# Row maxima and bias carried in spare rows of queries and keys, in the context attentions of a four-block kernel

### Which function is being tuned?

```python
q = split_heads(layernorm(x) @ Wq.T + bq)        # 16 heads of 8
k = split_heads(ctx @ Wk.T + bk)                 # 77 rows
v = split_heads(ctx @ Wv.T + bv)
scores = einsum('bhqd,bhkd->bhqk', q, k)
scores = (scores * tau + delta[:, None, None, :]) / sqrt(8)
p = softmax(scores, axis=-1)
x = x + einsum('bhqk,bhkd->bhqd', p, v) @ Wo.T + bo
```

### What does the change do?

Queries and keys get two sets of 128 rows. In each group of 32 rows, set 0 holds heads 0 to 2, set 1 holds head 3. Rows 24 to 27 of a group carry the row maxima on the query side (keys: -1), row 28 carries a one on the query side and delta on the key side. The maxima are added into the queries by VectorE (`v_less`). `pick`, `mT`, `deltaB`, `dl3` and `Delta` go. The taps of the convolution (`p_early`) stand behind the first row bias on GpSimd.

```diff
@@ pe_start, pe_keys (new)
-        e.matmul(ps[:, 7, 0:B * L], w["Wk"], view(K.ctxT, "p b l -> p (b l)"), start=True, stop=True, ...)
+        self.pe_keys(e, 0)
         ... values ...
+        e.wait_ge(*s.at("keys", 1))
+        self.pe_keys(e, 1)
+    def pe_keys(self, e, n):
+        e.matmul(o, self.w["Wk"][:, 128 * n:128 * n + 128], view(K.ctxT, "p b l -> p (b l)"), start=True, stop=False, ...)
+        e.matmul(o, K.bias_rows[0:1], K.delta[0:1], start=False, stop=True, ...)
@@ tensor
-        self.pe_queries(e, 0)
+        self.pe_queries(e, 0, 0)
+        self.pe_queries(e, 0, 1)
...
             if batch:
-                self.pe_queries(e, q // 4 + 1)
+                self.pe_queries(e, q // 4 + 1, 0)
             if q < self.NQ:
                 self.pe_less(e, q)
+            if batch:
+                self.pe_queries(e, q // 4 + 1, 1)
@@ pe_score
-        for x in range(2):
-            e.matmul(K.ps[:, first + x, 0:4 * L], K.ones3[p, 0:128], view(K.dl3[p, b], ...), start=True, stop=False, ...)
-        for x in range(2):
-            last = e.matmul(K.ps[:, first + x, 0:4 * L], self.qT[p, b % 2, 128 * t:128 * t + 128],
-                            view(self.kz[p, b], "p h l -> p (h l)"), start=False, stop=True, ...)
+        for n, heads in enumerate((slice(0, 3), slice(3, 4))):
+            for x in range(2):
+                last = e.matmul(K.ps[:, first + x, cols], self.qT[p, n, b % 2, 128 * t:128 * t + 128],
+                                view(self.kz[p, b, heads], "p h l -> p (h l)"), start=True, stop=True, ...)
@@ pe_less
-                e.matmul(..., self.kz[p, b, i, :], self.qT[p, b % 2, cols], start=True, stop=False, ...)
-            for j in range(4):
-                last = e.matmul(..., K.pick[p, i, :], self.mT[w % 2][p, :], start=False, stop=True, ...)
+                last = e.matmul(..., self.kz[p, b, i, :], self.qT[p, i // 3, b % 2, cols], start=True, stop=True, ...)
@@ vector
+            if rd == 0 and w < self.NW:
+                self.v_less(e, w)
+    def v_less(self, e, w):
+        s, q = self.s, self.qT[:, :, w // 2 % 2, 256 * (w % 2):256 * (w % 2) + 256]
+        e.wait_ge(*s.at("max_turn", w + 1))
+        e.tensor_tensor(q, q, bc(self.K.ps[:, 7, 0:256], 1, 2), ALU.add).then_inc(s("max_cols"), 1)
@@ scalar
-        self.a_max(e, 0)
...
-                self.a_queries(e, q // 4 + 1)
+                self.a_queries(e, q // 4 + 1, 0)
             for j in range(4):
+                if batch and j == 2:
+                    self.a_queries(e, q // 4 + 1, 1)
...
-            if rd == 1 and ahead:
-                self.a_max(e, w + 1)
@@ gpsimd
-            if self.beside:
-                self.beside.p_early(e)
             self.p_start(e)
...
             e.tensor_tensor(X, X, bc(self.w["bo"], 1, 4), ALU.add).then_inc(s("row_bias"), 1)
+            if b == 0 and self.beside:
+                self.beside.p_early(e)
@@ Prologue.vector, v_start
-        self.delta.vector(e)
```

More of the change, by code:

```diff
@@ L119, in __init__ @@
         self.ones3 = words(64).bitcast(BF16)
-        self.hm4 = words(4)
+        self.heads = words(5)
         self.iota8 = words(E)
@@ L144, in __init__ @@
         self.ctxk = tile3(B, D)
-        self.pick = tile3(4, L)
-        self.deltaT = words(B)
-        self.dl3 = view(words(2 * 4 * L).bitcast(BF16), "p (a b c) -> p a b c", a=B, b=4)
+        self.bias_rows = words(128)
+        self.delta = words(B * L)
         self.xweights("0")
@@ L157, in __init__ @@
         self.late = self.base + 12288 + 14000
-        self.zeros = m.mem[:, self.late - 1024:self.late]
+        self.zeros = m.mem[:, self.late:self.late + 1024]
     def xweights(self, n):
         words = self.m.words
-        self.xw[n] = {k: words(128) for k in ("Wq", "Wk", "Wv", "Wo", "bv", "bo")}
-        self.xw[n].update({k: words(1) for k in ("bq", "bk")})
+        self.xw[n] = {k: words(128) for k in ("Wv", "Wo", "bv", "bo")}
+        self.xw[n].update({k: words(256) for k in ("Wq", "Wk")})
+        self.xw[n].update({k: words(2) for k in ("bq", "bk")})
     def chunk(self, b):
@@ L178, in load_xw, with load_bias @@
         e.dma_start(self.xw[n]["bo"], self.d[f"L{n}bo"][0].partition_broadcast(128)).then_inc(sem, 16)
+    def load_bias(self, e, sem):
+        e.dma_start(self.bias_rows[0:1], self.d["bias_rows"]).then_inc(sem, 16)
+        e.dma_start(self.delta[0:1], self.d["delta"].rearrange("(o b) l -> o (b l)", o=1)).then_inc(sem, 16)
     def load_l2(self, e, i):
@@ L289, in __init__ @@
         self.K = K
-        self.delta = Delta(K, "delta", K.late)
         self.ends = [(K.s["first_cleared"], 4), (K.s["tau_scaled"], 1)]
@@ L297, in sync @@
         e.dma_start(K.ctxT, d["ctxT"]).then_inc(first, 16)
-        e.dma_start(K.hm4, d["hm4"]).then_inc(first, 16)
+        e.dma_start(K.heads, d["heads"]).then_inc(first, 16)
         e.dma_start(K.tauB, d["tau"].partition_broadcast(128)).then_inc(first, 16)
         e.dma_start(K.sel3, d["sel3"]).then_inc(first, 16)
-        e.dma_start(K.deltaT[0:L], d["deltaT"]).then_inc(first, 16)
-        e.dma_start(K.pick, d["pick"]).then_inc(first, 16)
+        K.load_bias(e, first)
         K.load_xw(e, "0")
-        self.delta.sync(e)
         after(e, self.ends)
@@ L350, in tensor @@
         pass
[L353 to L384, removed]
 class CrossAttention:
@@ L398 @@
     NQ = 2 * NW
-    TOTALS = dict(keys_mm=1, values_mm=1, keys=1, values=4, query_bias=1, value_frame=2, keys_spread=B, rows=NT, row_bias=B,
-                  rows_turned=B, cols=B, queries_mm=B, queries=B, scored=4 * NW, maxed=4 * NW, max_turn=NW, max_cols=NW,
+    TOTALS = dict(keys_mm=2, values_mm=1, keys=2, values=4, query_bias=2, value_frame=2, keys_spread=2 * B, rows=NT, row_bias=B,
+                  rows_turned=B, cols=B, queries_mm=2 * B, queries=2 * B, scored=4 * NW, maxed=4 * NW, max_turn=NW, max_cols=NW,
                   lessened=4 * NQ, exped=4 * NQ, weighed=NQ, att=NW, projected=NW, added=NW)
@@ L409, in __init__ @@
         words, tile3, tile4 = m.words, m.tile3, m.tile4
-        self.kTs = words(B * L)
+        self.kTs = tile3(2, B * L)
         self.kz = tile4(B, 4, L)
@@ L413, in __init__ @@
         self.oz = tile3(4, 32)
-        self.bqs = words(B)
-        self.deltaB = words(B)
-        self.qT = tile3(2, S)
+        self.bqs = tile3(2, B)
+        self.qT = tile4(2, 2, S)
         self.mx = [tile3(2, 128) for _ in range(2)]
-        self.mT = [words(256) for _ in range(2)]
         self.rcp = words(256)
@@ L423, in __init__ @@
         self.pt = [tile4(4, 2, 256) for _ in range(3)]
-        assert pt_where or m.at <= K.late - 1024
-        self.delta = Delta(K, "delta3", m.at) if early else None
+        assert pt_where or m.at <= K.late
         self.constants = (K.s["again"], 32) if early else (K.s["first"], 128)
@@ L438, in tensor @@
             self.pe_start(e)
-        e.wait_ge(*self.constants)
-        e.wait_ge(*s.at("keys", 1))
+        e.wait_ge(*s.at("keys", 2))
         self.pe_turn_rows(e, 0)
-        self.pe_queries(e, 0)
+        self.pe_queries(e, 0, 0)
+        self.pe_queries(e, 0, 1)
         for k in range(4):
@@ L468, in pe_start @@
         e.wait_ge(K.s["xw" + self.n], 128)
-        e.matmul(ps[:, 7, 0:B * L], w["Wk"], view(K.ctxT, "p b l -> p (b l)"), start=True, stop=True,
-                 skip_group_check=True).then_inc(s("keys_mm"), 1)
+        e.wait_ge(*self.constants)
+        self.pe_keys(e, 0)
         for b in range(B):
@@ L475, in pe_start @@
         last.then_inc(s("values_mm"), 1)
+        e.wait_ge(*s.at("keys", 1))
+        self.pe_keys(e, 1)
+    def pe_keys(self, e, n):
+        K, o = self.K, self.K.ps[:, 7, 0:B * L]
+        e.matmul(o, self.w["Wk"][:, 128 * n:128 * n + 128], view(K.ctxT, "p b l -> p (b l)"), start=True, stop=False,
+                 skip_group_check=True)
+        e.matmul(o, K.bias_rows[0:1], K.delta[0:1], start=False, stop=True, skip_group_check=True).then_inc(self.s("keys_mm"), 1)
     def pe_turn_rows(self, e, b):
@@ L482, in pe_turn_rows, with pe_queries @@
         K.turn_rows(e, K.XN, b, 7).then_inc(s("rows_turned"), 1)
-    def pe_queries(self, e, b):
+    def pe_queries(self, e, b, n):
         K, s = self.K, self.s
         e.wait_ge(*s.at("cols", b + 1))
-        e.matmul(K.ps[:, 7, :], self.w["Wq"], K.chunk(b), start=True, stop=True,
+        if n:
+            e.wait_ge(*s.at("queries", 2 * b + 1))
+        e.matmul(K.ps[:, 7, :], self.w["Wq"][:, 128 * n:128 * n + 128], K.chunk(b), start=True, stop=True,
                  skip_group_check=True).then_inc(s("queries_mm"), 1)
@@ L495, in pe_score @@
         if k == 0 and w % 2 == 0:
-            e.wait_ge(*s.at("queries", b + 1))
-            e.wait_ge(*s.at("keys_spread", b + 1))
+            e.wait_ge(*s.at("queries", 2 * b + 2))
+            e.wait_ge(*s.at("keys_spread", 2 * b + 2))
         if w:
@@ L501, in pe_score @@
             e.wait_ge(*s.at("maxed", 1))
-        for x in range(2):
[L503 to L506, removed]
-        for x in range(2):
```

(102 more changed lines are left out.)

### Where does the old version spend its time?

How to read it: one execution, slowest core, us unless ns; L and a number is a source line. 1 busy time by engine, 2 the same in 40 slices (tenths; PEclk the granted TensorE clock), 3 DMA queues, 4 the chain that set the end, 5 groups by cost and what they waited for, 6 DMA issues and landing times.

```text
span 2611.9 us, 83762 instructions
## 1 busy us (share of the span) xinstructions
PE 2277.1 (87%) x36496; PEld 1563.5 (60%) x36496; DVE 1921.7 (74%) x4237; ACT 1235.7 (47%) x2267; POOL 1172.9 (45%) x866
## 2 busy tenths in 40 slices
PE   6858868975999999999999999999999999788575
PEld 3536734442666666666767676666666666545454
DVE  4552266667998898988898989898989898455412
ACT  2423223333556556565555555556565656243221
POOL 1024510004665656565555656565666565200254
PEclk9969969977999999999999999999999999798687
DMA  7101110001111111012111211021111111210102
GB/s 248 59 20 27 31 45 2 1 1 29 35 31 35 38 52 45 22 35 64 43 31 35 64 43 31 23 70 33 31 35 31 35 39 35 80 38 10 21 24 73
DMA packets 62489, 107.07 MB, mean 41 GB/s; under 512 B 11885, under 2 KB 47122, under 8 KB 55596
## 3 DMA queue, kind: packets, MB, share of 16 engines
q1 hardware_dynamic: 57004, 93.45, 12.7%
q0 software_dynamic: 5120, 8.27, 1.4%
HBM read 42.68 MB, written 13.21 MB: 21 GB/s over the span
## 4 chain that ended last, share of the span: by engine, by line
PE 58%; issue 15%; DVE 14%; POOL 8%; another core or an unknown queue 2%; ACT 2%; DMA 1%; SPq 1%; POOLq 0%; DVEq 0%; ACTq 0%
PE ps L1975 9%; PE ps L2078 5%; PE ps L2057 5%; PE ps L1984 4%; POOL mem L2692 4%; PE ps L1996 4%; PE ps L2019 4%; PE ps L2034 2%; PE ps L2137 2%; PE ps L2123 2%; PE ps L2114 2%; POOL mem L2705 2%; PE ps L559 2%; PE ps L537 2%
## 5 line engine op out<-in xcount | busy, mean ns | idle before, releaser
L2692 POOL TENSOR_TENSOR mem<-mem 128x512 f32<-128x512 f32 x384 | 572.7, 1499 | 581.4 <-DVE mem L2252 577.9
L1975 PE MATMUL ps<-mem 128*128 128x512 f32 x768 | 382.7, 611 | 4.4 <-DVE mem L2252 1.3
L2531 ACT ACTIVATE mem<-ps 128x512 f32<-128x512 f32 x384 | 221.7, 604 | 156.1 <-PE ps L1996 155.6
L2510 ACT ACTIVATE mem<-ps 128x512 f32<-128x512 f32 x384 | 220.6, 598 | 126.5 <-PE ps L1975 82.5
L2247 DVE TENSOR_TENSOR mem<-ps,mem 128x512 f32<-128x512 f32 x384 | 258.5, 673 | 21.2 <-ACT mem L2510 20.9
L2252 DVE TENSOR_TENSOR mem<-ps,mem 128x512 f32<-128x512 f32 x384 | 260.8, 679 | 0.0
L1996 PEld LDWEIGHTS ps<-mem 128*128 128x128 f32 x1536 | 184.2, 142 | 110.1 <-issue 95.6
L2057 PEld LDWEIGHTS ps<-mem 64*64 64x64 f32 x12288 | 194.5, 136 | 82.8 <-issue 82.6
L2259 DVE TENSOR_REDUCE mem<-mem 128x16 f32<-128x1024 f32 x192 | 231.8, 1207 | 0.0
L2705 POOL TENSOR_TENSOR mem<-mem 128x1024 f32<-128x1024 f32 x96 | 182.3, 1899 | 96.2 <-DVE mem L2321 96.2
L1984 PE MATMUL ps<-mem 128*128 128x512 f32 x384 | 208.7, 627 | 10.1 <-ACT mem L2520 5.4
(11 more groups left out here) (290 smaller groups left out, 4216.4 us busy)
## 6 DMA issues: line engine op xcount, KB each, us to landing
mem<-mem SPq DMA_DIRECT2D x48, 768.0 KB, 5.8
mem<-in_Wqkv SPq DMA_DIRECT2D x6, 1536.0 KB, 6.6
mem<-mem SPq DMA_DIRECT2D x36, 256.0 KB, 3.5
y<-mem SPq DMA_DIRECT2D x8, 512.0 KB, 5.9
mem<-in_W12T SPq DMA_DIRECT2D x8, 512.0 KB, 8.0
mem<-y SPq DMA_DIRECT2D x16, 256.0 KB, 5.0
mem<-in_L3W SPq DMA_DIRECT2D x16, 256.0 KB, 5.6
mem<-in_L2Wo SPq DMA_DIRECT2D x6, 512.0 KB, 7.0
```

Of the source, the lines that this page charges most:

```text
L1975: e.matmul(self.K.ps[:, o, :], self.columns(u, bb), self.K.l2[l % 2]["Wqkv"][:, 512 * i:512 * i + 512], start=True, stop=True, skip_group_ ...
L2531: e.activation(to, view(self.K.ps[:, self.FEATURE[i], :], "p (c q) -> p c q", c=4), ACT.Copy).then_inc(s("placed"), 1)
L2692: e.tensor_tensor(t1[:, cols], t1[:, cols], self.T2[:, cols], ALU.add).then_inc(s("rotated"), 1)
```

### What were the times without the change?

| | |
|---|---|
| time, median of 3 runs | 2610.41 us (2604.59 to 2613.34) |
| the profiled execution's own time | 2613.65 us |
| its span in the profile | 2611.9 us |
| PE busy | 2277.1 us (87%) |
| PEld (weight loads) | 1563.5 us (60%) |
| DVE busy | 1921.7 us (74%) |
| ACT busy | 1235.7 us (47%) |
| POOL busy | 1172.9 us (45%) |
| 29 to 126 us (in attention 0): PE, DVE, ACT | 85.13, 54.75, 38.18 us of 97.00; clock 0.93 |
| 365 to 485 us (in attention 1): PE, DVE, ACT | 103.21, 87.11, 47.80 us of 120.00; clock 0.91 |
| 2315 to 2445 us (in attention 3): PE, DVE, ACT | 112.56, 74.55, 48.35 us of 130.00; clock 0.85 |

### Faster or slower?

The kernel now needs 2.6% more time.

The changed kernel takes 2678.17 us (median of 9 runs, 2669.92 to 2694.20) against 2610.82 us (10 runs). The ratio is 1.0262, 95% interval 1.0235 to 1.0289: slower by 61 to 75 us.

The account below looks back on a forecast made before the run. TensorE was taken to set the end in steady attention rounds, with one exception in each pair. About 7.5 us from three attentions, 6 from the taps and 1 from the deltas gave 14 us off: 2596 us, range 2580 to 2607.

Parts of the forecast that it names:

- Little of that should reach the end: Attention rounds: of about 42 us of removed matmuls, about 5 us kept per attention, 2.5 us after the second queries.
- the removed matmuls: Pick matmuls, two blocks a round in the steady rounds: 0.87 us in each of 48 rounds, about 42 us in all.
- half a microsecond in each window: Attention windows: each keeps 0.4 to 0.6 us of the saving, the last one 1.7 us.
- The rival outcome that the forecast named: Attention rounds: VectorE limits all, removed matmuls buy nothing, adds and longer starts cost; about 2628 us, chance of slower 0.10.
- the add on VectorE: Attention windows: 128x512 add priced at 0.67 us replaces a ScalarE copy; about 0.3 us more shows in each window.
- The second queries: Attention starts: matmul and move out cost 2 to 3 us each; in windows with a new batch, about 1.1 us.
- The taps behind the row bias: Start of attention 1: TensorE's 6.99 us idle before its first queries goes, all but 0.6 us; about 6 us won.
- The deltas no longer spread by VectorE: Start of attention 0: no longer held by the deltas, but second keys take most back; 1 us won.
- The doubled weight loads of the scores: Score matmuls in the attentions: twice the weight loads, paid for by the bf16 bias matmuls that go.

### Why was the prediction wrong?

The prediction was 2596 us (2580 to 2607), faster by 14; measured were 2678 us, slower by 61 to 75.

**Main cause.** Without the `pick` matmuls, which subtracted the maxima in the second product of keys by tokens, TensorE ran much of the three attention loops (from the first row maximum to the last residual add) at 1.2 GHz. The granted clock there was 0.76, 0.60 and 0.71 of 2.4 GHz, where it had been 0.93, 0.89 and 0.91. The loops grew by 72.5 us (430.7 against 358.2), and 57.5 of these are busy time of TensorE, though it had 190 passes fewer in each; 15.0 are idle time. With the second product of the changed kernel merely done twice, to as many matmuls as before, the clock came back to 0.95, 0.84 and 0.89, and the loops took 396.9 us. So taking out that work cost 34 us in the loops where it was to win.

The other 39 us (396.9 against 358.2) go with what the change added on the path. They are 31 us against 365.9, the loops of the kernel before with its taps alone moved, traced in the same series. That run has 18.3 us of waits for VectorE's add. Measured alone in the kernel before, the maxima on VectorE lengthened the loops by 39.5 us with their effect on the clock, the second queries by 10.7, the split scores by 1.2.

**The failed step: "Little of that should reach the end", with all durations kept.** The forecast had the removed matmuls win 42 us at most, and about half a microsecond in each window after the waits for VectorE. It saw that such waits lengthen, and that is what happened (1.03 to 1.88 us at the place read in both traces). It left out the clock: behind that wait it fell to 1.2 GHz, and groups of eight passes that had started 0.43 us apart started 0.85 us apart. The changed kernel then stayed at 1.2 GHz for long stretches, in the first loop from 124 us to its end, where the kernel before came back to the full clock after some 10 us. The pick matmuls alone taken out of the kernel before made it slower by 26 to 67 us, with the clock at 0.70, 0.50 and 0.62. So the sign of the term was wrong. Longer waits in sum are not what did it there: TensorE idled 44.6 us in those loops, against 48.5 before. That a wait is what brings each fall is a reading of the traces and was not tried by itself. The rival outcome that the forecast named, VectorE limiting every round at about 2628 us, had no clock in it either. The profile before had a warning: the three loops ran at 0.93, 0.89 and 0.91, so they already lost the full clock now and then.

**The mis-sized term: the add on VectorE, put at 0.3 us in each of 24 windows, 7 us.** The kernel before with only the maxima moved out by VectorE, pick matmuls kept, was 1.25% slower (25 to 41 us). The operation takes 0.69 us, close to the estimate, so its place is at fault. VectorE works in order, and in the last window of attention 1 the add stands behind a whole norm and the scaling of the convolution: the maxima were ready at 479.5 us, VectorE began on them at 485.5. TensorE waited 18.2 us in all for it, once 6.78 us; ScalarE's copy had cost it 1.4 us over the whole kernel. The remainder of the 25 to 41 us goes with the clock, which was lower too (0.91, 0.84, 0.82). The trace shows that but does not divide the two.

**What held.** The second queries: forecast 2 to 3 us at each start and about 1.1 us at each later batch, 16 to 19 us in all; doubled alone in the kernel before they cost 13 to 25 us. The taps behind the row bias: forecast 6 us, alone 5 to 14 us. The deltas no longer spread by VectorE: forecast 1 us; the first loop began at 33.1 us in place of 31.4, 1.7 us later with 3 us of second queries in front, so about 1.3 us came back. The doubled weight loads of the scores: forecast even with the bias matmuls that go; the split alone, without that credit, cost 0 to 10 us.

The parts measured alone do not add up to the whole: 1.78% for the removal, 1.25% for the maxima, 0.72% for the queries, 0.20% for the split, less 0.35% for the taps, make 3.6% against 2.6% measured. Their intervals together are about 0.9% to either side, so the times alone hardly tell the two apart. The loops do: 76.0, 39.5, 10.7 and 1.2 us make 127 us against 72.5, each from one execution. A likely reason, argued and not shown, is that removal and maxima both pull down the same clock, and a loop that runs at 1.2 GHz already can't lose it again. The bf16 bias that goes was not tried alone.

The Trainium skill, in "TensorE: Matmul & The Clock Gate" under "Part 1: The HAM clock gate", says that a monitor sets TensorE's clock by how busy it has lately been, at 1.2 or 2.4 GHz. The traces agree on the two levels, and on a fall behind a wait (1.88 us of it, then 0.50). The same page of the Trainium skill advises, under "Why this matters for your kernels", to keep TensorE continuously busy for full throughput. Here that was not enough: with the pick matmuls out, attention 1 ran 20 us without a gap in TensorE's record at 0.50. The measurement decides.

Left open: why the clock did not come back for so long in the changed kernel. Other matmuls in place of the removed ones, or the add placed ahead of the norm steps on VectorE, were not tried.

### What carries over to other kernels?

Where a loop's granted clock stands a little under 1.00, do not price removed matmuls by their duration alone: first ask which wait they filled, and what all that is left costs at half the clock (here groups of eight passes 0.85 us apart in place of 0.43). Before moving an operation to an engine that works in order, look at what stands ahead of it there at the moment the result is needed; 0.69 us of work became waits of up to 6.8 us. And a change of several parts is best timed part by part: moving the taps alone would have won 0.35%.

### What did the runs show of the hardware?

TensorE's record can be full and its clock still stay at half: in the kernel before without the pick matmuls, TensorE was busy for 145.68 of 158.70 us of attention 1's loop, at 0.50 throughout. With them, and so twice as many matmuls in the second product, the same loop had 0.89. Adding 256 redundant passes to each loop of the changed kernel made the loops 34 us shorter.
